# Banded attention: the keys of each kv head staged with zeros on the other head's rows, so that the score matmuls contract over 128 rows instead of 64

**Profile.** How to read it: one execution, slowest core, us unless ns; L and a number is a source line. 1 busy time by engine, 2 the same in 40 slices (tenths; PEclk the granted TensorE clock), 3 DMA queues, 4 the chain that set the end, 5 groups by cost and what they waited for, 6 DMA issues and landing times. The chain is left out here.

```text
span 3844.7 us, 57403 instructions
## 1 busy us (share of the span) xinstructions
PE 3100.1 (81%) x15554; PEld 1238.0 (32%) x15554; DVE 2801.0 (73%) x7002; ACT 2416.4 (63%) x3507; POOL 1178.7 (31%) x3736
## 2 busy tenths in 40 slices
PE   6999799954777777777777777307999999999879
PEld 1577333331222222222222222002333333333354
DVE  3466455555999999999999999886666666666516
ACT  2465122226999999999999999304555555555420
POOL 0121000034777777777677777200000000000000
PEclk9799899976999999999999999658999999999889
DMA  0000100015400000000000000001000000000000
GB/s 19 7 0 1 50 1 0 0 41 67 125 1 1 0 0 0 0 0 0 0 0 1 0 0 1 0 3 30 10 19 9 19 9 19 9 19 9 13 19 12
DMA packets 24347, 49.71 MB, mean 13 GB/s; under 512 B 6144, under 2 KB 13872, under 8 KB 24080
## 3 DMA queue, kind: packets, MB, share of 16 engines
q1 hardware_dynamic: 24208, 48.24, 5.2%
HBM read 34.20 MB, written 14.02 MB: 13 GB/s over the span
## 5 line engine op out<-in xcount | busy, mean ns | idle before, releaser
L1729 DVE SCALAR_TENSOR_TENSOR b_em<-banks,b_e 128x512 f32<-128x512 f32 x1024 | 650.6, 683 | 333.7 <-ACT b_e L1669 191.6
L1222 DVE MAX8 f_cand<-banks 128x8 f32<-128x256 f32 x2048 | 761.3, 416 | 91.0 <-PE banks L1105 88.2
L1669 ACT ACTIVATE b_e<-banks 128x512 f32<-128x512 f32 x1024 | 536.9, 605 | 452.9 <-PE banks L1583 452.9
L1105 PE MATMUL banks<-f_k,f_q 128*128 (+1 forms) x2048 | 563.1, 423 | 55.9 <-DMA f_k<-parts_k 46.9
L1214 DVE TENSOR_SCALAR_CACHE_REDUCE f_s<-banks 128x2048 f32<-128x2048 f32 x256 | 580.9, 2269 | 33.8 <-PE banks L1105 33.8
L1122 PE MATMUL banks<-f_ones,f_reject 128*128 128x512 bf16 x1024 | 377.7, 387 | 205.4 <-DVE f_cand L1222 195.8
L1163 ACT ACTIVATE f_unused<-f_s,nt 128x2048 bf16<-128x2048 f32 x256 | 509.0, 1988 | 50.9 <-DVE f_s L1214 50.9
L1177 ACT ACTIVATE f_s<-f_s,nt 128x2048 bf16<-128x2048 f32 x256 | 508.9, 1988 | 3.8 <-POOL nt L1360 3.6
L1171 ACT ACTIVATE f_unused<-f_s,f_b1s 128x2048 bf16<-128x2048 f32 x256 | 509.1, 1989 | 3.2 <-POOL f_b1s L1342 3.2
L1606 PE MATMUL banks<-b_e,b_v 128*32 128x512 f32 x2048 | 490.6, 598 | 0.0
L1607 PE MATMUL banks<-b_em,b_v 128*32 128x512 f32 x2048 | 490.6, 598 | 0.0
(11 more groups left out here) (370 smaller groups left out, 4541.8 us busy)
## 6 DMA issues: line engine op xcount, KB each, us to landing
f_q<-parts_q SPq DMA_DIRECT2D x36, 128.0 KB
f_k<-parts_k SPq DMA_DIRECT2D x36, 128.0 KB
stacks_q<-f_q SPq DMA_DIRECT2D x4, 1152.0 KB
stacks_k<-f_k SPq DMA_DIRECT2D x4, 1152.0 KB
b_km<-stacks_k SPq DMA_DIRECT2D x16, 288.0 KB
b_q<-stacks_q SPq DMA_DIRECT2D x16, 288.0 KB
b_kt<-stacks_k SPq DMA_DIRECT2D x16, 288.0 KB
e_gu<-in_w_gu SPq DMA_DIRECT2D x17, 184.0 KB, 2.5
```

The source lines that it names most:

```text
L1105: return pe.matmul(ps[:, bank + j], qs[:, ds(h, 1), i * P:(i + 1) * P].rearrange("p a q -> p (a q)"), ks[:, ds(h, 1), j * BLK:(j + 1) * BL ...
L1222: dve.max(cand[t % 2][:, 8 * n:8 * n + 8], ps[:, NB + n // 2, (n % 2) * PART:(n % 2 + 1) * PART]).then_inc(near_read, 1)
L1669: act.activation(e[j % KEPT][:], ps[:, M_BANK[j % BATCH]], ACT.Exp).then_inc(exp_done, 1)
L1729: dve.scalar_tensor_tensor(out=em[j % KEPT][:], in0=ps[:, T_BANK[j % BATCH]], scalar=0.0, in1=e[j % KEPT][:], op0=ALU.is_ge, op1=ALU.mult) ...
```

**Starting point.**

- median of 3 runs: 3850.59 us (3844.91 to 3852.16)
- the profiled execution: 3846.43 us, span 3844.7 us, mean granted clock 0.913
- PE, DVE, ACT, POOL busy: 81%, 73%, 63%, 31% of the span
- first and last score matmul (L461): 133.6 us and 373.3 us from the start
- L461, PE matmul records: 1024, median 269 ns, 64 rows by 64 columns, 128 elements wide

**Task.**

```python
q = rmsnorm((x @ wq.T).reshape(B, T, H, HD), q_norm_w)     # H 16, HD 64
k = rmsnorm((x @ wk.T).reshape(B, T, KV, HD), k_norm_w)    # KV 4
v = (x @ wv.T).reshape(B, T, KV, HD)
k = jnp.repeat(k, rep, axis=2)
v = jnp.repeat(v, rep, axis=2)
scores = jnp.einsum('bqhd,bkhd->bhqk', q, k) / jnp.sqrt(jnp.float32(HD))
mask = (i >= j) & (i - j < WIN)                            # WIN 64
scores = jnp.where(mask, scores, -jnp.inf)
attn = jax.nn.softmax(scores, axis=-1)
y = jnp.einsum('bhqk,bkhd->bqhd', attn, v).reshape(B, T, H * HD)
return y @ wo.T
```

**Modification.** Each key buffer becomes two. One holds the lower 64 rows of the keys and zeros in the upper, the other the reverse; VectorE writes the zeros once at the start, and GpSimd copies each half of the rows by itself, two copies a half. The score matmuls take all 128 rows of the queries against the buffer that is zero on the other head, so that the product is the same. TensorE also no longer waits for the exponential ahead of scores whose bank was read three or more units ago.

```diff
--- before.py
+++ after.py
@@ -375,7 +375,7 @@
 
 
     UN, LOOK, RING = 8, 3, 4
-    loaded, staged, piece = sem("w_loaded"), sem("w_staged"), sem("w_piece")
+    loaded, staged, piece, cleared = sem("w_loaded"), sem("w_staged"), sem("w_piece"), sem("w_cleared")
     s_ready, m_ready, nb_ready, p_ready = sem("w_scores"), sem("w_max"), sem("w_nbias"), sem("w_probs")
     t_ready, taken = sem("w_turned"), sem("w_taken")
     pv_done, rd_ready, y_ready = sem("w_weighed"), sem("w_rden"), sem("w_y")
@@ -386,7 +386,8 @@
 
         wo = sb("w_wo", [P, 8, D])
         q_t = [sb(f"w_q{b}", [P, 8, P]) for b in range(2)]
-        k_t = [sb(f"w_k{b}", [P, 2, 3, WIN0]) for b in range(2)]
+
+        k_t = [[sb(f"w_k{b}{half}", [P, 2, 3, WIN0]) for half in range(2)] for b in range(2)]
         v_one = [sb(f"w_v1{b}", [P, 256]) for b in range(2)]
         v_two = [sb(f"w_v2{b}", [P, 256]) for b in range(2)]
         probs = [sb(f"w_p{b}", [P, 2, P]) for b in range(RING)]
@@ -421,19 +422,22 @@
                 lower, upper = slice(0, WIN0), slice(WIN0, P)
                 first = isinstance(n, int) and n == 0
                 pool.tensor_copy(q_t[b][:], w["q"][:, :, ds(n * P, P)])
-                pool.tensor_copy(k_t[b][:, :, 0:2].rearrange("p c g j -> p c (g j)"), w["k"][:, :, ds(n * P + WIN0, P)])
-                pool.tensor_copy(k_t[b][:, :, 2], w["k"][:, :, ds(n * P, WIN0)]).then_inc(piece, 1)
-                pool.wait_ge(piece, 1)
-                pool.tensor_copy(v_one[b][lower], w["v"][lower, ds(n, 1)].rearrange("p a d -> p (a d)")).then_inc(piece, 1)
-                pool.wait_ge(piece, 2)
-                if first:
-                    pool.memset(v_one[b][upper], 0.0).then_inc(piece, 1)
-                else:
-                    pool.tensor_copy(v_one[b][upper], w["v"][upper, ds(n - 1, 1)].rearrange("p a d -> p (a d)")
-                                     ).then_inc(piece, 1)
+                pool.tensor_copy(v_two[b][:], w["v"][:, ds(n, 1)].rearrange("p a d -> p (a d)")).then_inc(piece, 1)
+                for half, rows in enumerate((lower, upper)):
+                    pool.wait_ge(piece, half + 1)
+                    k = k_t[b][half][rows]
+                    pool.tensor_copy(k[:, :, 0:2].rearrange("p c g j -> p c (g j)"), w["k"][rows, :, ds(n * P + WIN0, P)])
+                    pool.tensor_copy(k[:, :, 2], w["k"][rows, :, ds(n * P, WIN0)])
+                    if half == 0:
+                        last = pool.tensor_copy(v_one[b][rows], w["v"][rows, ds(n, 1)].rearrange("p a d -> p (a d)"))
+                    elif first:
+                        last = pool.memset(v_one[b][rows], 0.0)
+                    else:
+                        last = pool.tensor_copy(v_one[b][rows], w["v"][rows, ds(n - 1, 1)].rearrange("p a d -> p (a d)"))
+                    last.then_inc(piece, 1)
                 pool.wait_ge(piece, 3)
                 pool.sem_clear(piece)
-                pool.tensor_copy(v_two[b][:], w["v"][:, ds(n, 1)].rearrange("p a d -> p (a d)")).then_inc(staged, 1)
+                pool.sem_inc(staged, 1)
 
             stage(0, 0)
             pool.wait_ge(staged, 1)
@@ -447,10 +451,10 @@
         @block.tensor
         def _(pe):
             def scores(k, u, b, early, first_tile):
-                if not early:
+
+                if not early and S_AGO[UN * b + u] < LOOK:
                     pe.wait_ge(p_ready, k - S_AGO[UN * b + u] + 1)
                 o = ps_s(b, u)
-                r = slice((u % 2) * HD0, (u % 2 + 1) * HD0)
                 pe.matmul(o, c["identb"][:],
                           c["maskb"][:, 0 if first_tile else 1].rearrange("p a s -> p (a s)")[:, 0:2 * P]
                           .rearrange("p (m s) -> p m s", m=2), start=True, stop=False, skip_group_check=True)
@@ -459,7 +463,7 @@
                     for blk in range(2):
                         rows = slice(blk * WIN0, (blk + 1) * WIN0)
                         last = pe.matmul(o[rows, m].rearrange("p (g j) -> p g j", g=2),
-                                         q_t[b][r, ch, rows], k_t[b][r, ch // 4, 0:(3 - blk):(2 - blk)],
+                                         q_t[b][:, ch, rows], k_t[b][u % 2][:, ch // 4, 0:(3 - blk):(2 - blk)],
                                          start=False, stop=True, skip_group_check=True)
                 last.then_inc(s_ready, 1)
 
@@ -530,6 +534,7 @@
                             output(n - 1, u)
 
             pe.wait_ge(loaded, 16)
+            pe.wait_ge(cleared, 4)
             pe.wait_ge(staged, 1)
             for u in range(LOOK):
                 scores(u, u, 0, True, True)
@@ -543,6 +548,11 @@
 
         @block.vector
         def _(dve):
+            for b in range(2):
+                for half in range(2):
+                    other = slice((1 - half) * HD0, (2 - half) * HD0)
+                    dve.memset(k_t[b][half][other].rearrange("p c g j -> p (c g j)"), 0.0).then_inc(cleared, 1)
+
             def take(k, u):
                 dve.wait_ge(t_ready, k + 1)
                 if not (isinstance(k, int) and k < 2):
```

**After the run.** New time over old: 0.9934, so faster.

The changed kernel took 3823.28 us (median of 4 runs, 3822.63 to 3827.57) against 3849.97 us for the kernel before, measured beside it: 26.7 us less, a ratio of 0.9934, 95% interval 0.9922 to 0.9947. The profiled execution took 3822.88 us with a span of 3821.2 us and a mean granted clock of 0.917.

What follows compares the result with a forecast made beforehand. The prediction took TensorE to bound the attention stage: 109 x 0.14 + 19 x 0.28 = 20.6 us, less a fifth for late turned probabilities and 1 us for staging, left 15.5 us gained: 3835 us, range 3820 to 3848.

Steps and rivals of the forecast that it cites:

- TensorE bounds the stage, and what shortens its sequence shortens the kernel: Attention stage: TensorE is busy throughout its stretches, VectorE and ScalarE at about 63%, so shortening TensorE's sequence shortens the kernel.
- The score matmuls do not stream faster over 128 rows: Score matmuls: they already stream one column per cycle, 54 ns for 128 elements, which contracting over 128 rows can't improve.
- A pause goes, because the scores and the weighing of the values now have the same tile shape: Between scores and weighing: one of three gaps, read as the array emptying before a shape change, goes, about 0.14 us a unit.
- Its size at full clock: The gap removed in the 109 units at full clock: 109 x 0.14 us, before a fifth off for late turned probabilities.
- The first 19 units stay at half clock and gain only a pause of double length, 19 x 0.28 us less a fifth, about 4 us: Some 19 of 128 units run at about half clock (0.52), where the gap should be twice as long: 19 x 0.28 us.
- The longer first staging costs 1 us, the memsets run beside it: Before the first scores: two more key copies cost 1 us; the memsets run beside it, GpSimd being 8.4 of 40 us busy.
- The removed wait is worth nothing: TensorE's wait ahead of the scores: it repeats one the turn just before has had; no gain was counted for removing it.

**Why the time was forecast too high: the pauses right, the clock missed.**

**What the time was made of.** The kernel went from 3850.0 to 3823.3 us, 26.7 us less. The attention stage alone went from 239.3 to 209.7 us. With the scores over 128 rows in the first 19 of 128 units only, and over 64 rows elsewhere, it took 220.7 us. So 18.6 us come from the first 19 units, and their main cause is the clock: TensorE ran 3.4 us of the stage at half clock instead of 44.4 us. 11.0 us come from the other 109, and their cause is a change of tile shape that no longer takes place. With the two groups exchanged (64 rows in the first 19 units only) they read 20.1 and 9.5 us. An estimate of the clock's part: a unit of the kernel before took 2.50 us at half clock (its weighing at 140.60 us, the next at 143.11 us) and 1.44 us at full, so 41 us less at half clock are worth 41 x (1 - 1.44 / 2.50) = 17 us; the remaining 1 to 2 us of the first 19 units are pauses. The rest of the program, unchanged, ran 5.3 us longer in the profile after than in the one before; over the seven kernels profiled it varied by 8 us. The forecast had a gain of 15.5 us, to 3835 us. The time fell inside its range, 3820 to 3848 us, but most of the gain came from the clock, which the forecast did not have.

**TensorE bounds the stage, and what shortens its sequence shortens the kernel: right.** Its records fill the stage before and after (40.00 and 39.85 of 40 us from 190 to 230 us).

**The score matmuls do not stream faster over 128 rows: right.** Eight of them last 0.66 us against 0.65 us, at a pitch of 56 ns for 128 elements against 54 ns.

**A pause goes, because the scores and the weighing of the values now have the same tile shape: right, and shown by itself.** The forecast read 0.14 us a unit out of the idle time between the last score matmul and the first weight load of the weighing. That idle time fell from 21.7 to 0.7 us over the stage. When one matmul of 16 columns was put between the two, it cost 3.3 us in the stage with 128*64 weights and 28.5 us with 64*64 weights, and the whole kernel took 3822.8 and 3849.8 us. Nothing differs between these two but the rows of one small tile, so 0.10 us is the price of one change of tile shape, averaged over the stage. The Trainium skill, page "TensorEngine Tiling (Array Packing)", section "Key Properties", states that changing the tiling mode drains the engine; the runs agree, with 25.2 us for 256 such changes.

**Its size at full clock: right.** 109 units at full clock were put at 109 x 0.14 us less a fifth for waits, 12.2 us; they gave 11.0 us (9.5 us by the exchanged run), 0.09 to 0.10 us a unit. A unit that waits for nothing gained the whole 0.14 us (1.44 to 1.30 us). What was swallowed shows as waits that grew: ahead of the weighing for VectorE's copy from 3.2 to 5.3 us, ahead of the mask matmul for the exponential from none to 2.8 us.

**The first 19 units stay at half clock and gain only a pause of double length, 19 x 0.28 us less a fifth, about 4 us: wrong, and the step that failed.** The forecast took the half clock up to 178 us as given. It is not: with the change the granted clock was back at 1.00 (2.4 GHz) at 138.4 us, and these units gave 18.6 us. Nor is the pause of double length: with a 64*64 tile put between, it cost 0.14 us at half clock against 0.10 us at full, before the same extra matmul. The cause is the contraction over 128 rows in these units:

- With the scores of these 19 units alone put back to 64 rows the clock stayed at 0.50 (1.2 GHz) until 181.4 us and the kernel took 3840.0 us, 16.8 us more than the changed one.
- With these 19 units alone over 128 rows the clock was back at 140.4 us, and it stayed at full although everything after was over 64 rows.
- With two more changes of shape in every unit, 128-row scores and more pauses than before, the clock was back at 140.5 us all the same. At half clock its next matmul began 1.05 us after the scores' start, and in the kernel before 1.04 us. So the density of the stream is not what did it.

The trace of the kernel before held a hint. TensorE was busy for 10.00 of every 10 us from 140 to 178 us and got only 0.50, and the clock rose at 178.8 us, during the first run of 16 records of 128*128 in a row, the output projection of the first tile, which began at 175.5 us. With the first 19 units put back to 64 rows it rose during the same projection again (from 178.0 us, risen at 181.4 us). By the page "TensorE: Matmul & The Clock Gate" of the Trainium skill, section "What's actually happening", the half clock is the default and activity releases it, judged by how busy the engine has been. This trace agrees in that the clock fell to half (at 134.4 us) after the engine had stood idle from 129.4 to 133.4 us, but here an engine busy all the time did not get it back for 44 us. Whether the 128 rows of the tile or the values in them bring it back was not tried.

**The longer first staging costs 1 us, the memsets run beside it: mis-sized, 0.3 us.** The first mask matmul started at 133.9 us against 133.4 us; the idle time of TensorE before it was 4.29 us against 4.00 us, ended by GpSimd's staging where it had been ended by a transfer.

**The removed wait is worth nothing: right.** With it put back the stage took 209.6 us against 209.7 us, and the kernel 3820.8 us.

**What to carry to other kernels.**

Look at the order of tile shapes on TensorE before counting columns: where a 64-row matmul stands between others of 128 rows, padding its contraction with zeros cost no time in the stream and saved 0.10 us for each change of shape here. Its price was GpSimd's time for the copies, 10.02 against 8.40 us of 40, which nothing waited for after the start. When a stretch runs at half clock with TensorE busy throughout, don't take that clock as fixed: ask what kind of matmuls ends it, since contracting over 128 rows in the first two tiles alone was worth more (18.6 us) than all the pauses saved in the fourteen after (11.0 us). The clock then held with 64-row scores too, in units with an output projection every 14 us; so for the clock alone, padding where a stage begins after an idle stretch was enough.

**What the runs showed of the hardware.**

- A change between 128*64 and 64*64 weights cost about 0.10 us at full clock even around a matmul of 16 columns, and 0.14 us at half clock; without the change that matmul cost 0.03 us.
- The profile shows the pause as idle time of the weight load that "issue" ended, but only where the weights are not loaded under it: with two changes a unit, 22.4 us stood ahead of the first and 0.6 us ahead of the second.
- TensorE stayed at 0.50 for 44 us without standing still, on a mix of 128*128, 64*64 and 128*64 tiles; with 128*64 in place of 64*64 in the first units it was back at 1.00 between 138.4 and 140.5 us, in all five kernels that had them so.
- Once at 1.00, the mix with 64*64 tiles kept the full clock from 180 us to the end of the stage. It is not quite the same mix: an output projection of 128*128 tiles then comes in every 14 us (191.31 and 205.58 us), where none stood between 134 and 175 us. Between two of them, for 12 us, the clock held; whether it would have held without them was not tried.
